# Centred Wv is transposed by DMA instead of by TensorE

## The chip, the cores and the metric

The kernel runs on the 8 cores of one Trainium2 chip. Each core works on one of the eight sequences (8,192 tokens of 1,024 channels), and no core waits for another. The metric is the time of the slowest core in device microseconds; the median of 3 runs is given.

## What is computed

One layer with two halves around the residual x: a linear attention and a gated feed-forward part, each on a layer-normalised input and with a layer-normalised output. Biases, the shapes' names and the other weights' set-up are left out here.

```python
# attention half, per sequence, H = 16 heads of 64
n  = layernorm(x)
q, k, v = heads(n @ Wq + bq), heads(n @ Wk + bk), heads(n @ Wv + bv)
qp = relu(q @ rw) + 1e-6            # rw: 64 x 64 per head
kp = relu(k @ rw) + 1e-6
kv = kp.T @ v                       # summed over all 8192 tokens
out = (qp @ kv) / (qp @ kp.sum(0) + 1e-6)
x  = x + layernorm(out @ Wo + bo)
# feed-forward half, with the token before (x_prev)
n  = layernorm(x)
xr, xk = mu_r*n + (1-mu_r)*n_prev, mu_k*n + (1-mu_k)*n_prev
y  = sigmoid(xr @ W_r.T) * (relu(xk @ W_k.T)**2 @ W_v.T)
x  = x + layernorm(y)
```

## The kernel before, in words

**Phase A** goes over the tokens once, in 64 tiles of 128, to make k, v and the sum kv. The input comes twice: as x (tokens on partitions, float32, loads on SyncE's queue into 8 slots, line 1232) for the mean and the variance, and as xt (channels on partitions, cast to bf16, loads on GpSimd's queue, 512 tokens at a time in two halves, line 1116, three buffers) for the products. TensorE computes K tile u with the weights `WP` and V tile u with `VW`, 16 matmuls of 128x512 each (line 237), and a product that adds tile u to kv (line 268, "kv product"). The layer norm's mean is taken out of the weights instead of the tokens: every weight row is centred. VectorE scales a K tile with 1/std and adds the bias (`k_out`, line 572), and clips it (`k_max`, line 580); ScalarE scales a V tile (`v_out`, line 921). The 1/std of four tiles comes from VectorE's sums and negated means (`x_sum`, `x_neg`, lines 554, 560) and ScalarE's squares, logarithm and exponential (`x_sq`, lines 901, 909, 913). GpSimd adds up kp (`k_add`, line 1134).

**The weights** are brought in before and during this phase, 128 rows at a time ("chunk"): numbers 0 to 7 are Wk, 8 to 15 Wv, 16 to 23 Wq, 24 to 31 Wo. SyncE loads a chunk into one of eight float32 slots (`w_load`, line 1222), ScalarE forms its row means (`w_sum`, line 882), VectorE centres it into one of eight bf16 slots `wc` (`centre`, line 539), TensorE multiplies its eight 128x128 blocks (`fold`, line 226) and VectorE or ScalarE copies the 128x1024 result out of PSUM (`fold_out`, lines 546, 889). For Wk and Wq the factor of `fold` is the block of rw, so that q @ rw and k @ rw become one product. For Wv it is the identity `idn`: the product only transposes the chunk's blocks, since the Wv rows come with the output channels on partitions and `VW` needs the input channels there.

**The order** is written out by hand, engine by engine, and held together by semaphores. PSUM is used as a ring of three pairs of banks; `PLAN` lists who takes the next pair, and `take` waits until the holder three places earlier has been copied out. K tiles 0 to 3 go ahead of V tile 0 (LAG = 3). On TensorE a K tile is followed by two products of Wv chunks, four times over; V tile 0 waits for all eight copies (semaphores feA and feD). SyncE's queue holds x 0 to 3, the eight Wv chunks, x 4 to 7, then one x tile per step; a Wv chunk's load waits until the Wk chunk in the same slot is centred. On ScalarE `v_out(0)` stands behind `x_sq` of tiles 4 to 7. GpSimd loads xt tile 0 at once, tile 1 when chunk 12 has landed, and starts its k_adds when all Wv chunks are centred (semaphore cen at 16); xt tile 2 goes out after the second k_add.

The later transposing transfers of the kernel (`h2_transpose`, line 1250) put a tile of 128 tokens x 1,024 channels in bf16 into the layout with channels on partitions, one per token tile in phase B. TensorE, VectorE and ScalarE start when GpSimd's set-up semaphore `mset` is 1.

## Time and profile before

| | us |
|---|---|
| median of 3 runs (1713.07 to 1717.05) | 1716.37 |
| profiled execution | 1713.64 |
| its span on the slowest core (the eight: 1700.2 to 1711.9) | 1711.9 |
| TensorE matmuls busy in it | 1629.9 (95%) |
| VectorE, ScalarE, GpSimd busy | 1018.1, 935.2, 338.5 |

The profile is of core 2, the slowest. The span runs from the first to the last instruction; the execution's own time is the span and what lies around it, 1.7 us. A busy TensorE is not TensorE at its peak, as a matmul's end is modelled. Times in the timeline are from the span's start; "[3.69 <-DMA RT<-xt]" says that the engine sat idle for 3.69 us and that the load of xt released it. Names: RST are the float32 weight slots, RWC the centred ones (`wc`), RW is `WP`, RV is `VW`, RX the x slots, RT the xt buffers, RRW the blocks of rw, RYF the K and V tiles, RKA the running sum of kp. "SPq" is SyncE's queue. The second figure of a landing row is the time from the issue to the landing. For the DMA engines a share of 1 means that all 16 were busy.

### The profile page before, as it was taken

Reading aid. Unit: us, or ns where it says so; the run is one execution under the profiler, and the core shown is the slowest. Engines: PE = TensorE matmul, PEld = TensorE weight load, DVE = VectorE, ACT = ScalarE, POOL = GpSimd, SP = SyncE. Lnnn points to the kernel's source line nnn. Section 1 sums busy time; section 2 is a strip of 40 time slices with the busy share of each in tenths; the row PEclk is TensorE's granted clock in tenths of the full one; section 3 lists DMA queues with packets and bytes.
Section 4 is the critical chain, followed back from the end, with each engine's and each line's share of the span. In section 5 each row is a group of like instructions: output and inputs, shape, how many; then the busy total and the mean of one; then the engine's idle time right before and its main releaser. Section 6 shows DMA issues by size and latency. Waiting matters only on the chain.

```text
span 1711.9 us, 25242 instructions; the slowest of 8 cores (1700.2 to 1711.9 us)
## 1 busy us (share of the span) xinstructions
PE 1629.9 (95%) x7901; PEld 762.1 (45%) x8060; DVE 1018.1 (59%) x1439; ACT 935.2 (55%) x1620; POOL 338.5 (20%) x220
## 2 busy tenths in 40 slices
PE   2899999998999899999999999999999999999986
PEld 1445444443444344444444444444444444444433
DVE  4644443332324758677586776866768667686683
ACT  3545443332323557666576675756657567575553
POOL 1333443333324210110201101012010120101000
PEclk9999999998999999999999999999999999999998
DMA  9898879779651302432424324244242442423212
GB/s 251 187 261 126 179 141 127 139 113 117 147 86 32 56 7 50 130 87 67 130 50 130 99 56 132 47 129 116 43 132 44 130 126 39 128 42 123 99 26 98
DMA packets 148018, 180.74 MB, mean 106 GB/s; under 512 B 81072, under 2 KB 113840, under 8 KB 147888
## 3 DMA queue, kind: packets, MB, share of 16 engines
q1 hardware_dynamic: 110688, 138.75, 27.2%
q0 software_dynamic: 37200, 40.38, 19.7%
q8 instruction: 67, 1.10, 0.3%
q14 instruction: 63, 0.52, 0.1%
HBM read 168.58 MB, written 33.59 MB: 118 GB/s over the span
## 4 chain that ended last, share of the span: by engine, by line
PE 88%; DMA 4%; DVE 2%; issue 2%; ACT 2%; SPq 0%; DVEq 0%; POOL 0%; ACTq 0%; POOLq 0%
PE PS L237 60%; PE PS L475 12%; PE PS L341 12%; DMA RT<-xt 2%; DMA RX<-x 2%; PE PS L348 2%; PE PS L268 1%; DVE RV L788 1%; ACT junk L1011 1%; DVE RV L779 0%; ACT junk L997 0%; DVE RYF L737 0%; PE PS L410 0%; SPq L1222 0%; DVE RYF L572 0%
## 5 line engine op out<-in xcount | busy, mean ns | idle before, releaser
L475 PE MATMUL PS<-RV,RST 128*128 128x512 bf16 x1002 | 241.4, 382 | 11.6 <-DVE RV L779 8.6
L237 PE MATMUL PS<-RW,RT 128*128 128x512 bf16 x993 | 234.2, 387 | 13.8 <-DMA RT<-xt 10.4
L572 DVE SCALAR_TENSOR_TENSOR RYF<-PS,rstd,RKB 128x1024 bf16<-128x1024 f32 x64 | 82.1, 1283 | 273.2 <-PE PS L237 268.5
L237 PE MATMUL PS<-RV,RT 128*128 128x512 bf16 x1001 | 229.9, 379 | 3.2 <-DVE RV L546 2.1
L921 ACT ACTIVATE RYF<-PS,rstd 128x1024 bf16<-128x1024 f32 x64 | 71.2, 1113 | 286.0 <-PE PS L237 276.9
L237 PE MATMUL PS<-RWC,RW 128*128 128x512 bf16 x1004 | 222.6, 379 | 1.7 <-DVE RYF L737 0.7
L237 PE MATMUL PS<-RST,RV 128*128 128x512 bf16 x1004 | 222.4, 379 | 1.1
L237 PE MATMUL PS<-RWO,RT 128*128 128x512 bf16 x988 | 219.1, 379 | 1.1
L341 PE MATMUL PS<-RT,RWQ 128*128 128x512 bf16 x940 | 209.7, 379 | 1.1
L706 DVE TENSOR_TENSOR RYF<-PS,boB 128x1024 f32<-128x1024 f32 x64 | 78.4, 1225 | 214.5 <-PE PS L237 211.1
L1134 POOL TENSOR_TENSOR RKA<-RKA,RYF 128x1024 f32<-128x1024 f32 x64 | 141.9, 2217 | 290.2 <-DVE RYF L580 273.1
L1149 POOL TENSOR_TENSOR RT<-RT,rB 128x1024 bf16<-128x1024 bf16 x60 | 126.6, 2134 | 328.8 <-DVE RYF L759 275.9
L1116 POOL DMA_DIRECT2D RT<-xt x62 | 47.8, 772 | 581.4 <-PE PS L341 538.1
L475 PEld LDWEIGHTS PS<-RV,RST 128*128 128x128 bf16 x1024 | 100.6, 98 | 133.4 <-issue 15.2
L237 PEld LDWEIGHTS PS<-RWC,RW 128*128 128x128 bf16 x1024 | 100.1, 98 | 121.7 <-issue 1.1
L237 PEld LDWEIGHTS PS<-RV,RT 128*128 128x128 bf16 x1024 | 99.9, 98 | 121.9 <-issue 2.0
L237 PEld LDWEIGHTS PS<-RST,RV 128*128 128x128 bf16 x1024 | 100.2, 98 | 120.8
L237 PEld LDWEIGHTS PS<-RW,RT 128*128 128x128 bf16 x1024 | 98.9, 99 | 123.7 <-issue 21.5
L237 PEld LDWEIGHTS PS<-RWO,RT 128*128 128x128 bf16 x1008 | 98.6, 98 | 119.0
L341 PEld LDWEIGHTS PS<-RT,RWQ 128*128 128x128 bf16 x960 | 93.8, 98 | 112.6
L1090 ACT ACTIVATE RW<-PS 128x1024 bf16<-128x1024 f32 x64 | 65.5, 1023 | 138.9 <-PE PS L237 138.9
L797 DVE TENSOR_SCALAR RW<-PS 128x512 bf16<-128x512 f32 x128 | 88.3, 691 | 74.7 <-PE PS L475 73.2
(115 smaller groups left out, 1914.2 us busy)
## 6 DMA issues: line engine op xcount, KB each, us to landing
RX<-x SPq DMA_DIRECT2D x128, 512.0 KB, 8.5
out<-RYF SPq DMA_DIRECT2D x64, 512.0 KB, 6.4
RT<-xt POOLq DMA_DIRECT2D x62, 512.0 KB, 10.4
RST<-wkT SPq DMA_DIRECT2D x8, 512.0 KB, 15.4
RST<-wvT SPq DMA_DIRECT2D x8, 512.0 KB, 24.5
RST<-wqT SPq DMA_DIRECT2D x8, 512.0 KB, 28.0
RST<-wo SPq DMA_DIRECT2D x8, 512.0 KB, 20.7
rB<-rsd SPq DMA_DIRECT2D x16, 256.0 KB, 3.4
```

The costliest lines, as they stand in the source:

```text
L237: ins = pe.matmul(p[:, half * 512:(half + 1) * 512], lhs(kd), rhs(kd, half), start=(kd == 0), stop=(kd == NCH - 1))
L341: ins = pe.matmul(bank(b), WQ[:, kd, c * 128:(c + 1) * 128], (h1T1 if i == 1 else h1T)[:, kd, :], start=(kd == 0), stop=(kd == NCH - 1))
L348: pe.matmul(bank(b), ksbd[:, c, :], qn[:, c, :], start=True, stop=True).then_inc(sem["pn"], 1)
L475: ins = pe.matmul(bank(b), WF[:, kd, c * 128:(c + 1) * 128], xk[:, kd, :], start=(kd == 0), stop=(kd == NCH - 1))
L572: v.scalar_tensor_tensor(KP[:, u % KPR, :], pair(pair_no("K", u)), rstd[:, u:u + 1], bkB[:, :], OP.mult, OP.add).then_inc(sem["kst"], 1)
L706: v.tensor_tensor(YF[:, s % 2, :], pair(s % 2), boB[:, :], OP.add).then_inc(sem["ye"], 1)
L797: v.tensor_scalar(kact[:, c, :], bank(4 + (2 * c + 2) % 3), 0.0, None, OP.max).then_inc(sem["kr"], 1)
L921: sc.activation(VV[:, u % VR, :], pair(pair_no("V", u)), AF.Copy, scale=rstd[:, u:u + 1]).then_inc(sem["vev"], 1)
L1090: sc.activation(rr[:, s, :], pair(s % 2), AF.Sigmoid).then_inc(sem["sg"], 1)
L1116: g.dma_start(dst[:, hs, :], xtv[:, hs, j * TT:(j + 1) * TT]).then_inc(sem[sm], 16)
L1134: g.tensor_tensor(kac, kac, KP[:, u % KPR, :], OP.add).then_inc(sem["kacc"], 1)
L1149: g.tensor_tensor(buf[:, sl, :], buf[:, sl, :], rB[:, :].unsqueeze(1).broadcast_to([128, 2, TT]), OP.mult).then_inc(sem["h1s"], 1)
```

## The change

The eight products with the identity and their eight copies are gone, and with them `idn` and its set-up. In their place SyncE issues eight transposing DMA transfers, each from a centred chunk `wc[:, c, :]` (128 x 1024, bf16) to the columns of `VW` that the copy wrote. They are counted on a new semaphore `vtr`, 16 each. V tile 0 waits for vtr at 128, and so does the centring of chunk 16, which writes the first slot again. The numbering of the folds closes up: Wq's follow Wk's. On VectorE the centrings of Wv stand in another order, on ScalarE the eight sums follow each other. On SyncE the eight transfers stand behind the Wv loads and ahead of the loads of x 4 to 7; each waits until its chunk is centred.

```diff
-    for m in range(LAG + 1):
-        PLAN.append(("K", m))
-        PLAN += [("F", 8 + 2 * m), ("F", 9 + 2 * m)]
+    PLAN += [("K", m) for m in range(LAG + 1)]
     PLAN.append(("V", 0))
...
                                     wc[:, n % 8, j * 128:(j + 1) * 128],
-                                    idn[:, :] if 8 <= n < 16
-                                    else rwbd[:, n % 8, :],
+                                    rwbd[:, n % 8, :],
...
                 if u == 0:
-                    pe.wait_ge(sem["feA"], 8)
-                    pe.wait_ge(sem["feD"], 8)
+                    pe.wait_ge(sem["vtr"], 128)
...
-                if n >= 8:
+                if 8 <= n < 16:
                     v.wait_ge(sem["fold"], n - 7)
+                elif n == 16:
+                    v.wait_ge(sem["vtr"], 128)
...
-            x_sum(0)
-            for u in range(3):
-                x_sum(u + 1)
+            for u in range(4):
+                x_sum(u)
                 x_neg(u)
-            x_neg(3)
-            for m in range(LAG + 1):
-                centre(8 + 2 * m)
-                centre(9 + 2 * m)
+            for n in range(8, 13):
+                centre(n)
+            k_out(0)
+            centre(13)
+            centre(14)
+            k_max(0)
+            k_out(1)
+            centre(15)
+            k_max(1)
+            for m in range(2, LAG + 1):
                 k_out(m)
-                fold_out(8 + 2 * m, VW)
                 k_max(m)
...
-            for m in range(LAG + 1):
-                w_sum(8 + 2 * m)
-                w_sum(9 + 2 * m)
-                fold_out(9 + 2 * m, VW)
+            for n in range(8, 16):
+                w_sum(n)
...
-            g.memset(idn[:, :], 0.0).then_inc(sem["su"], 1)
...
-            g.affine_select(out=idn[:, :], in_=idn[:, :],
-                            compare_op=OP.not_equal, fill=1.0, base=0,
-                            pattern=[[-1, 128]], channel_multiplier=1
-                            ).then_inc(sem["mset"], 1)
...
             for n in range(8, 16):
                 w_load(n)
+
+            for c in range(NCH):
+                sy.wait_ge(sem["cen"], 9 + c)
+                sy.dma_start(VW[:, :, c * 128:(c + 1) * 128], wc[:, c, :],
+                             transpose=True).then_inc(sem["vtr"], 16)
             for n in range(4, 8):
                 x_load(n)
```

On TensorE, from the products for Wk to V tile 1. Before (products with the identity read `idn`, K tiles write from RW, V tiles from RV):

```order
L226 MATMUL PS<-RRW,RWC 128x128 x64
L284 MATMUL PS<-RRW,RYF 128x128 x8
L237 MATMUL PS<-RW,RT 128x512 x16
L226 MATMUL PS<-idn,RWC 128x128 x16
L237 MATMUL PS<-RW,RT 128x512 x16
L226 MATMUL PS<-idn,RWC 128x128 x16
L237 MATMUL PS<-RW,RT 128x512 x16
L226 MATMUL PS<-idn,RWC 128x128 x16
L237 MATMUL PS<-RW,RT 128x512 x16
L226 MATMUL PS<-idn,RWC 128x128 x16
L237 MATMUL PS<-RV,RT 128x512 x16
L237 MATMUL PS<-RW,RT 128x512 x16
```

and in the changed kernel, up to V tile 1 and the first kv product (L263):

```order
L223 MATMUL PS<-RRW,RWC 128x128 x64
L279 MATMUL PS<-RRW,RYF 128x128 x8
L233 MATMUL PS<-RW,RT 128x512 x64
L233 MATMUL PS<-RV,RT 128x512 x16
L233 MATMUL PS<-RW,RT 128x512 x16
L233 MATMUL PS<-RV,RT 128x512 x16
L263 MATMUL PS<-RYF 128x128 x8
```

The four K tiles now stand together, with nothing between the last of them and V tile 0.

On VectorE, between the negated mean of x 3 and the sums of x 4 in the changed kernel (RWC is written by `centre`, RKB is the K bias, RYF the K tiles):

```order
L534 TENSOR_SCALAR RWC<-RST,wneg 128x1024 x5
L567 SCALAR_TENSOR_TENSOR RYF<-PS,rstd,RKB 128x1024
L534 TENSOR_SCALAR RWC<-RST,wneg 128x1024 x2
L575 TENSOR_SCALAR RYF<-RYF 128x1024
L567 SCALAR_TENSOR_TENSOR RYF<-PS,rstd,RKB 128x1024
L534 TENSOR_SCALAR RWC<-RST,wneg 128x1024
L575 TENSOR_SCALAR RYF<-RYF 128x1024
L567 SCALAR_TENSOR_TENSOR RYF<-PS,rstd,RKB 128x1024
L575 TENSOR_SCALAR RYF<-RYF 128x1024
L567 SCALAR_TENSOR_TENSOR RYF<-PS,rstd,RKB 128x1024
```

Before, two centrings, `k_out`, a copy (L546) and `k_max` stood there four times over. The first `k_out` moved behind the fifth centring, and the eighth centring stands ahead of the third `k_out`.

On SyncE's queue, from the x tiles 0 to 3 on. Before:

```order
L1222 DMA RST<-wkT 128x1024 x8
L1232 DMA RX<-x 128x1024 x4
L1222 DMA RST<-wvT 128x1024 x8
L1232 DMA RX<-x 128x1024 x9
L1222 DMA RST<-wqT 128x1024
```

and in the changed kernel:

```order
L1214 DMA RST<-wkT 128x1024 x8
L1224 DMA RX<-x 128x1024 x4
L1214 DMA RST<-wvT 128x1024 x8
L1265 DMA_TRANSPOSE RV<-RWC 128x8x128 x8
L1224 DMA RX<-x 128x1024 x9
L1214 DMA RST<-wqT 128x1024
```

The loads of x 4 and all that follow it stand behind the eighth transposing transfer.

## Rows read from the trace of the kernel before

**Rows 1.** The page's head and its chain of waits

```profile
span 1711.9 us, 25242 instructions; the slowest of 8 cores (1700.2 to 1711.9 us)
PE 88%; DMA 4%; DVE 2%; issue 2%; ACT 2%; SPq 0%; DVEq 0%; POOL 0%; ACTq 0%; POOLq 0%
```

**Rows 2.** TensorE's timeline: start us, us, engine line operation [idle, releaser]

```profile
40.30 5.71 PE L237 MATMUL PS<-RW,RT 128*128 128x512 bf16 x15 [3.69 <-DMA RT<-xt]
67.52 1.06 PE L226 MATMUL PS<-idn,RWC 128*128 128x128 bf16 x16
70.63 3.40 PE L237 MATMUL PS<-RV,RT 128*128 128x512 bf16 x15 [2.06 <-DVE RV L546]
73.86 3.62 PE L237 MATMUL PS<-RW,RT 128*128 128x512 bf16 x16
80.77 0.61 PE L268 MATMUL PS<-RYF 128*128 128x128 bf16 x8
```

**Rows 3.** ScalarE's timeline, columns as above

```profile
47.31 1.06 ACT L882 ACTIVATE junk<-RST 128x1024 bf16<-128x1024 f32 x1
48.55 1.06 ACT L882 ACTIVATE junk<-RST 128x1024 bf16<-128x1024 f32 x1
77.12 1.15 ACT L901 ACTIVATE junk<-RX,negm 128x1024 bf16<-128x1024 f32 x1
78.99 1.11 ACT L921 ACTIVATE RYF<-PS,rstd 128x1024 bf16<-128x1024 f32 x1
```

**Rows 4.** VectorE's timeline, columns as above

```profile
50.70 1.27 DVE L572 SCALAR_TENSOR_TENSOR RYF<-PS,rstd,RKB 128x1024 bf16<-128x1024 f32 x1
53.02 0.41 DVE L580 TENSOR_SCALAR RYF<-RYF 128x1024 bf16<-128x1024 bf16 x1
54.27 0.75 DVE L539 TENSOR_SCALAR RWC<-RST,wneg 128x1024 bf16<-128x1024 f32 x1 [0.84 <-ACT junk L882]
70.52 2.34 DVE L554 TENSOR_REDUCE xsum<-RX 128x1 f32<-128x1024 f32 x2
```

**Rows 5.** The transposing transfers of h2: ns min/median/max, first and last start; landing

```profile
L1250 SPq DMA_TRANSPOSE RT<-RKB x64: 1232/1233/1832, 579.3 to 1643.3; - x64
DMA to landing us min/median/max: 3.0/3.0/4.4
```

**Rows 6.** Issues and landings: last Wv chunk; x 4 to 11; xt tile 1

```profile
L1222 SPq DMA_DIRECT2D RST<-wvT x1: 2643/2643/2643, 35.3 to 35.3; - x1
DMA to landing us min/median/max: 18.2/18.2/18.2
...
L1232 SPq DMA_DIRECT2D RX<-x x8: 434/1113/2897, 38.0 to 47.7; - x8
DMA to landing us min/median/max: 17.8/20.5/22.6
...
L1116 POOL DMA_DIRECT2D RT<-xt x2: 740/771/802, 49.5 to 50.3; - x2
DMA to landing us min/median/max: 13.3/16.7/20.1
```

**Rows 7.** Stretches: length, busy PE PEld DVE ACT POOL, clock, DMA share, GB/s

```profile
72.00:74.00 2.00, 2.00 (x11) 0.90 (x10) 2.00 (x4) 0.88 (x1) 2.00 (x3) 1.00 0.00 0
644.00:646.00 2.00, 1.95 (x10) 0.90 (x10) 2.00 (x3) 1.82 (x6) 0.00 (x0) 1.00 0.68 131
```

**Rows 8.** The page's DMA queues: packets, MB, share of 16 engines' span

```profile
q1 hardware_dynamic: 110688, 138.75, 27.2%
q0 software_dynamic: 37200, 40.38, 19.7%
```

**Rows 9.** GpSimd's first two k_adds in its timeline

```profile
67.95 4.64 POOL L1134 TENSOR_TENSOR RKA<-RKA,RYF 128x1024 f32<-128x1024 f32 x2 [16.87 <-DVE RWC L539]
```

**Rows 10.** TensorE after a wait at 401 us, and the stretch's clock

```profile
408.08 6.33 PE L237 MATMUL PS<-RW,RT 128*128 128x512 bf16 x16 [6.74 <-DMA RT<-xt]
409.00:410.00 1.00, 1.00 (x4) 0.33 (x3) 0.00 (x0) 0.00 (x0) 0.00 (x0) 0.50 1.00 93
```

More of the change, by code:

```diff
@@ L27 @@
     "su", "mset", "kz", "rwl", "rwc", "bqx", "smc", "bol", "wst0", "wst1", "wst2", "wst3",
-    "wst4", "wst5", "wst6", "wst7", "wsum", "cen", "fold", "feA", "feD",
+    "wst4", "wst5", "wst6", "wst7", "wsum", "cen", "vtr", "fold", "feA", "feD",
     "wrl", "wfl", "wvl", "bkx", "b1", "b1e", "b2", "b2e", "bos", "boc",
@@ L108, in build_program @@
         junk = e(nc.sbuf_tensor("junk", [128, 2, D], BF16))
-        idn = e(nc.sbuf_tensor("idn", [128, 128], BF16))
         ones = e(nc.sbuf_tensor("ones", [128, 128], BF16))
@@ L197, in fold_evicted @@
             if n >= 16:
-                return sem["feA"], 8 + n - 15
+                return sem["feA"], 4 + n - 15
             return (sem["feA"] if n % 2 else sem["feD"]), n // 2 + 1
@@ L289, in tensor @@
                 k_a(m)
-                fold(8 + 2 * m)
-                fold(9 + 2 * m)
             v_a(0)
@@ L338, in q_chunk @@
                     if i == 0:
-                        pe.wait_ge(sem["feA"], 16)
+                        pe.wait_ge(sem["feA"], 12)
                 for kd in range(NCH):
@@ L887, in fold_out @@
                 c = n % 8
-                sc.wait_ge(sem["fold"], n + 1)
+                sc.wait_ge(sem["fold"], n + 1 if n < 8 else n - 7)
                 sc.activation(dst[:, :, c * 128:(c + 1) * 128],
@@ L1104, in gpsimd @@
             g.memset(lneps[:, :], LNEPS).then_inc(sem["su"], 1)
-            g.wait_ge(sem["su"], 5)
+            g.wait_ge(sem["su"], 4)
             g.memset(maskbd[0:64, 0:64], 1.0).then_inc(sem["su"], 1)
-            g.memset(maskbd[64:128, 64:128], 1.0).then_inc(sem["su"], 1)
-            g.wait_ge(sem["su"], 7)
-            g.affine_select(out=idn[:, :], in_=idn[:, :],
-                            compare_op=OP.not_equal, fill=1.0, base=0,
-                            pattern=[[-1, 128]], channel_multiplier=1
-                            ).then_inc(sem["mset"], 1)
+            g.memset(maskbd[64:128, 64:128], 1.0).then_inc(sem["mset"], 1)
             def xt_load(j, dst, sm):
@@ L1121, in gpsimd @@
             xt_load(0, XT[0], "xt0")
+            g.wait_ge(sem["mset"], 1)
             g.memset(kac, 0.0).then_inc(sem["kz"], 1)
@@ L1174, in gpsimd @@
                     if n == 0:
-                        g.wait_ge(sem["fold"], 24)
+                        g.wait_ge(sem["fold"], 16)
                     if n == 4:
```

## The prediction

> **What bounds the kernel now.** I read the chain of waits of the whole span first: TensorE is 88% of it [rows 1], so the end moves when TensorE starts its unbroken run earlier or later, or when it is held up inside it. Next comes TensorE's timeline of the first 81 us. The reader should see a broken stretch (K matmuls and identity products with gaps, 40.30 to 68.6) and, from the first V tile at 70.63, an unbroken one: V tile 0, K tile 4, V tile 1, and at 80.77 the kv product of tile 0 [rows 2]. I use 80.77 as the measuring point: what the change adds or takes before it goes through to the end unless a later wait absorbs it.
>
> What could hold the point 80.77? Its product needs v_out(0) on ScalarE, and that stands in program order behind the squares of x tiles 4 to 7. ScalarE squares tile 7 at 77.12 and starts v_out(0) at 78.99, done at 80.10 [rows 3]. So there are two paths, 0.7 us apart: TensorE's own work from 70.63, and the load of x tiles 4 to 7 with its statistics. Before the change the second starts at 70.52, when VectorE is through with centring and copies [rows 4].
>
> **What the change removes.** 64 products with the identity (a pair of blocks, 16 of them, took 1.06 us [rows 2]), about 4.2 us of TensorE, and eight copies of 1,024 columns out of PSUM, four on each of ScalarE and VectorE, about a microsecond each by the like of the k_out row [rows 4]. All lie ahead of 70.6. They are worth something only if V tile 0 starts earlier. The gpsimd memset and affine_select that go cost under 0.5 us and only bring the first xt load forward; K tile 0 starts the chain that ScalarE's squares hold anyway, so I count nothing.
>
> **When the transposes can be issued.** ScalarE's sums of Wv start at 47.31 and come every 1.24 us (48.55 less 47.31) [rows 3], without the copies between them now. The sum of chunk 12 ends at 47.3 + 5 x 1.24 = 53.5, that of chunk 15 at 57.2. VectorE: centre 12 to 54.4 (0.75 each), k_out(0) 1.28 to 55.7, centres 13 and 14 to 57.2, k_max 0.41, k_out(1) to 58.9, centre 15 to 59.6 [rows 4]. The last transpose is issued at about 59.7. Alone, one of this very shape lands 3.0 us after its issue, with 1.23 us on the queue [rows 5]: V tile 0 could start at 62.7. This is the optimistic bound, 7.9 us ahead of 70.63.
>
> **What they meet on the DMA engines.** The 64 transposes of the trace run with nothing else in flight. These eight do not. The last Wv chunk lands at 35.3 + 18.2 = 53.5; x tile 11 lands at 47.7 + 22.6 = 70.3, and the second half of xt tile 1 at 50.3 + 20.1 = 70.4 [rows 6]. So after 53.5 the slowest engine needs 16.9 us for eight x loads (tiles 4 to 11) and xt 1. Now eight transposes stand ahead of those x loads. What does one cost? In 644 to 646 us one transpose is all there is: share 0.68 of 2.00 us, 131 GB/s, that is 262 KB in 1.36 us of all engines [rows 7]. Eight are 10.9 us. An x load costs, by its queue's average, 27.2% x 1711.9 / 138.75 MB x 0.524 MB = 1.76 us, eight 14.1. xt 1 is, by its queue's average, 19.7% x 1711.9 / 40.38 MB x 1.05 MB = 8.8 us, which would leave 16.9 - 8.8 = 8.1 for the eight x loads [rows 8]. These are the two ends. So the last transpose, put where those eight loads were, lands at 70.4 + 10.9 - 14.1 = 67.2 to 70.4 + 10.9 - 8.1 = 73.2. GpSimd adds a little: its k_adds now start at 59.6 instead of 67.95, so that xt 2 is issued near 59.6 + 4.64 = 64.2 [rows 9] and takes part of the engines from about 66 on. I take 72.0.
>
> One page speaks against this size: the Trainium skill, Advanced Engine Details and Errata, section X-Bar Transpose (TRN2), says that transposing DMAs are as fast as plain ones and gives 350 to 400 GB/s. By it eight would need about 5.6 us instead of 10.9. The row above shows 193 GB/s within the busy part, so I keep 1.36. Another page, VectorE: DVE Perf Modes, section Rules for kernel authors, advises TensorE for a 128x128 transpose if PSUM is an acceptable destination; by it the products would stay, and this sum agrees in sign.
>
> **V tile 0 and the clock.** K tile 3 needs k_out(0) at 55.7 and ends near 59.2. Then TensorE has nothing until the last transpose. A wait of 6.74 us at 401 to 408 was followed by sixteen matmuls at a granted clock of 0.50 (1.2 GHz) that took 6.33 us [rows 10]; at 2.4 GHz sixteen take 3.62, and tiles follow each other every (80.77 - 73.86) / 2 = 3.45 [rows 2]. That is 2.7 more. Here the wait is longer still. So V tile 0 runs 72.1 to 72.1 + 3.45 + 2.7 = 78.3, K tile 4 to 81.7, V tile 1 to 85.2. The measuring point moves from 80.77 to 85.2: +4.4 us.
>
> **The x tiles.** x 4 to 7 wait on the same queue behind the last transpose. Four loads of 1.76 after 72.0 land tile 7 at 79.0. From there: sum 1.2, negated mean 0.3, square 1.34, logarithm and exponential 0.5, v_out(0) 1.1 = 4.4 us [rows 3, 4], so 83.5. That is 1.7 us short of 85.2, and hidden. Should the transposes be quick (V tile 0 at 63), this path becomes the later one: x loads are issued only from 61 on, in before from 38.0 [rows 6]. The margin between the two paths, 0.7 us before, stays thin whichever leads.
>
> **What comes later.** x tiles 8 to 11, xt 2 and the Wq chunks follow later than before by the 10.9 us of added transfer, less an idle stretch that can take them: the engines were at 0.00 in 72 to 74 us [rows 7]. I expect the backlog to end before K tile 8 needs xt 2; priced at 0 to +2 us, I take 0.5. The wait at 401 to 408 is set by a slow xt load issued relative to TensorE's progress; it moves along.
>
> **Sum.** +4.4 + 0.5 = +5 us. The profiled execution took 1713.64 with a span of 1711.9, that is 1.7 us around it; it would come to 1718.6. The median of the three runs, 1716.37, lies 2.7 above that execution; the forecast is 1716.4 + 5.0 = 1721.4.
>
> **Rivals.**
> - Faster. The transposes are 256-byte pieces that slip between the xt pieces and cost nobody anything; place: the engines between 53.5 and 63. V tile 0 starts at 62.7 to 64, ends by 70, V tile 1 by 77; x 7 lands by 70, v_out(0) is done at 74.5. Point 76 to 77: -4 to -5 us, 1712. For it: each alone is only 1.36 us. Against: no load of that stretch landed in under 13.3 us [rows 6], and xt 1 is in it. It decides if the last transpose lands before 66.
> - No change. Transposes at twice the speed of the row, or few collisions: V tile 0 at 67, V tile 1 ends 67 + 6.2 + 6.9 = 80.1; or V tile 0 early but x 7 landing at 75 to 77, v_out(0) done 79.5 to 81.5. Point within 1.5 us of 80.77: 1715 to 1718. The page on X-Bar transposes above leads here. Both paths being close speaks for it.
> - Much slower. With xt 1 beside them the loads of x 4 to 11 took 17.8 to 22.6 us to land [rows 6]. If each transpose piece waits for an xt piece of xt 1 and again of xt 2, the last one lands with xt 2's first half, near 77 to 79: V tile 0 at 78, point at 91: +10 us, 1726. For it: contention is what all loads here show. Against: it would need the full weight of xt 2.
> - The change not doing what it says isn't likely: the transfer is the same operation as the later ones.
>
> **How the numbers follow.** Forecast case (+2 to +8) 0.46, much slower (+8 to +14) 0.16, no change (-2 to +2) 0.22, faster 0.16. About 0.3%, 5.1 us, is what a measurement of this kernel can tell from no change. Slower by more than that: half the forecast case plus all of the much slower, 0.39, taken as 0.40; faster by more: nearly all of its case, 0.13, since its 4 to 5 us need only the 0.5 us of the first xt load on top; the rest, 0.47, is within. The forecast's own range is 1718 to 1725. The range for 8 in 10 reaches into both rivals: 1711.5 to 1729.
>
> **What would show it.** In the new timeline: the last transpose's issue at 59 to 61 and its landing (72; under 66 and the faster rival holds; over 76 and the slower one). The eight landings against 3.0 us. V tile 0's start and whether its sixteen matmuls take 6.2 or 3.5 us. x tile 7's landing at 79, v_out(0) done at 83.5, kv product 0 at 85.2. If V tile 0 starts before 65 and the kv product after 80, the x tiles were the bound and my order of the two paths is wrong. If the point moves as said but the end does not, a later wait absorbed it.

## The result and the profile after

The changed kernel is slower. Over twelve runs each its median is 1725.70 us against 1717.28 of the kernel before, 8.4 us more. Five of the 24 runs took 4 to 17% longer, with a lower granted clock on the cores of one die where the cores are on record; the ratio is taken without them and is 1.0048, with a 95% interval of 1.0033 to 1.0063 (medians without them: 1724.30 and 1716.71). The forecast was 1721.4, slower by 5; its range of 1711.5 to 1729 holds the time. The size lies at the border of the forecast case (+2 to +8) and the rival "much slower" (+8 to +14), and the mechanism at work was mostly the latter's.

The page of the profiled execution, of its slowest core, core 3 (span 1722.3; before 1711.9 [rows 1]):

```profile
span 1722.3 us, 25246 instructions; the slowest of 8 cores (1709.4 to 1722.3 us)
PE 1631.8 (95%) x7996; PEld 757.0 (44%) x7996; DVE 1013.1 (59%) x1435; ACT 931.9 (54%) x1616; POOL 339.0 (20%) x218
PE 84%; DMA 7%; ACT 2%; DVE 2%; SPq 2%; issue 2%; DVEq 0%; POOL 0%; ACTq 0%; POOLq 0%
```

TensorE is as busy as before, and its share of the chain fell from 88% to 84%. The time is in waits. TensorE's timeline of the start, columns as in rows 2:

```profile
39.39 11.92 PE L233 MATMUL PS<-RW,RT 128*128 128x512 bf16 x48 [4.86 <-DMA RT<-xt]
54.23 3.61 PE L233 MATMUL PS<-RW,RT 128*128 128x512 bf16 x16 [2.92 <-DVE RYF L567]
78.92 5.71 PE L233 MATMUL PS<-RV,RT 128*128 128x512 bf16 x16 [21.08 <-DMA RV<-RWC]
84.47 3.62 PE L233 MATMUL PS<-RW,RT 128*128 128x512 bf16 x16
87.93 3.62 PE L233 MATMUL PS<-RV,RT 128*128 128x512 bf16 x16
95.12 0.61 PE L263 MATMUL PS<-RYF 128*128 128x128 bf16 x8 [3.58 <-ACT RYF L920]
```

This answers to rows 2. V tile 0 starts at 78.92 instead of 70.63, after 21.08 us without work, and the kv product of tile 0 comes at 95.12 instead of 80.77. The two kernels' profiles have different slowest cores, so I also took the mean over all eight. V tile 0: 70.5 before, 78.4 after. Kv product: 80.8 before (80.3 to 81.2), 92.7 after (89.3 to 96.2). The measuring point moved by 11.9 us.

Where is the last transpose? The transposing transfers of Wv (columns: ns on the queue min/median/max, first and last start), and below them the seventh and the eighth alone:

```profile
L1265 SPq DMA_TRANSPOSE RV<-RWC x8: 1232/2914/9045, 48.0 to 73.4; - x8
DMA to landing us min/median/max: 3.2/8.6/14.2
...
L1265 SPq DMA_TRANSPOSE RV<-RWC x1: 9045/9045/9045, 64.2 to 64.2; - x1
DMA to landing us min/median/max: 13.6/13.6/13.6
...
L1265 SPq DMA_TRANSPOSE RV<-RWC x1: 3356/3356/3356, 73.4 to 73.4; - x1
DMA to landing us min/median/max: 5.4/5.4/5.4
```

Three things are to be seen against rows 5. The landing takes 8.6 us in the middle and up to 14.2, not 3.0. SyncE's queue itself is held up: issuing the seventh took 9.05 us, so the eighth, whose chunk was centred at 57.6, went out at 73.4 and landed at 78.8. And everything behind it in that queue goes out later still. On VectorE (the last centring, then the sums of x 4 and 5) and on ScalarE (the square of x 7, then v_out(0)):

```profile
56.85 0.74 DVE L534 TENSOR_SCALAR RWC<-RST,wneg 128x1024 bf16<-128x1024 f32 x1
82.55 1.22 DVE L549 TENSOR_REDUCE xsum<-RX 128x1 f32<-128x1024 f32 x1 [20.02 <-DMA RX<-x]
86.52 1.22 DVE L549 TENSOR_REDUCE xsum<-RX 128x1 f32<-128x1024 f32 x1 [2.74 <-DMA RX<-x]
```

```profile
92.00 1.15 ACT L900 ACTIVATE junk<-RX,negm 128x1024 bf16<-128x1024 f32 x1
93.86 1.11 ACT L920 ACTIVATE RYF<-PS,rstd 128x1024 bf16<-128x1024 f32 x1
```

VectorE waits 20 us for x tile 4. ScalarE's square of x 7 comes at 92.00 instead of 77.12, v_out(0) at 93.86 instead of 78.99 [rows 3], and TensorE's kv product waits 3.58 us for it.

The DMA engines meanwhile (columns as in rows 7):

```profile
42.00:50.00 8.00, 8.00 (x38) 3.56 (x37) 3.32 (x6) 6.80 (x13) 1.15 (x2) 1.00 0.74 195
70.00:76.00 6.00, 0.00 (x0) 0.00 (x0) 0.00 (x0) 0.00 (x0) 0.00 (x0) 0.50 1.24 175
```

In 42 to 50 us, where the x loads used to be, the engines were at 0.74. In 70 to 76 they are over-full by their records and move 175 GB/s. What they do there can be counted in the trace's packet records; the pieces of xt are 1 KB each at the destination, those of a transpose 256 bytes. Core 3, pieces started in each stretch on all 16 engines together (stretches in which both queues had much to do, and two without xt):

```
us       transposing pieces   xt pieces
54-56          313               314      xt tile 1
56-58          121               116
58-60          229               231
62-64         1989                 0      no xt in flight
68-70          124               130      xt tile 2
70-72          217               220
72-74          308               305
76-78         1622                11      xt 2 through
```

In these stretches there is one transposing piece for each xt piece. At that rate a transpose of 1,024 pieces needs as long as 1,024 xt pieces, and that is an entire xt tile. Without xt about a thousand pieces start per microsecond. One for one is the most that the transposes got, not a rule that holds everywhere. On core 3 itself, 66 to 68 us has 35 of them to 108 of xt. While the middle 800 pieces of an xt tile went out, cores 3 and 7 started 785 to 813 transposing pieces. Beside xt 1 core 4 started 767 and the other five 244 to 388; beside xt 2 cores 5 and 6 started 777 and 698 and the other four 307 to 352. What holds them below one for one is not shown.

**Where the other 3.5 us went.** The point moved by 11.9 us, the time by 8.4. Adding up each core's waits of TensorE for an xt load behind the measuring point gives, as a mean over the cores, 2.5 us before and 1.6 after. The mean span rose from 1705.0 to 1715.6, by 10.6. So the mean span is the measuring point, plus those waits, plus a rest: 1705.0 - 80.8 - 2.5 = 1621.7 before and 1715.6 - 92.7 - 1.6 = 1621.3 after. So 0.9 of the 3.5 us are shorter waits for xt, and 0.4 the rest. The other 2.2, between 10.6 and 8.4, do not come from the slowest core: in the profiled executions it rose by 10.4 (1711.9 to 1722.3), as much as the mean. Most of it (1.7) is the chance of single executions: before, the profiled execution lies 3.6 us below its kernel's median, and after, 1.9. The sum will be used for all runs below.

### The profile page after: what moved, and what is told of

Its sections match the earlier page's. It is cut to its first block, busy times and chain, and to the rows that moved or that the text cites. A ratio compares the mean times of both kernels' runs of the same rounds, so it can differ in the third digit from the quotient of the medians.

```text
span 1722.3 us, 25246 instructions; the slowest of 8 cores (1709.4 to 1722.3 us)
## 1 busy us (share of the span) xinstructions
PE 1631.8 (95%) x7996; PEld 757.0 (44%) x7996; DVE 1013.1 (59%) x1435; ACT 931.9 (54%) x1616; POOL 339.0 (20%) x218
## 4 chain that ended last, share of the span: by engine, by line
PE 84%; DMA 7%; ACT 2%; DVE 2%; SPq 2%; issue 2%; DVEq 0%; POOL 0%; ACTq 0%; POOLq 0%
PE PS L233 56%; PE PS L468 12%; PE PS L334 12%; DMA RT<-xt 4%; DMA RX<-x 2%; SPq L1265 2%; PE PS L341 2%; PE PS L263 1%; DVE RV L787 1%; ACT junk L1008 1%; ACT junk L994 0%; DVE RV L778 0%; ACT junk L900 0%; DVE RYF L736 0%; SPq L1214 0%
## 5 line engine op out<-in xcount | busy, mean ns | idle before, releaser
L233 PE MATMUL PS<-RV,RT 128*128 128x512 bf16 x1024 | 233.5, 381 | 21.1 <-DMA RV<-RWC 21.1
L705 DVE TENSOR_TENSOR RYF<-PS,boB 128x1024 f32<-128x1024 f32 x64 | 78.4, 1225 | 213.5 <-PE PS L233 211.7
L1087 ACT ACTIVATE RW<-PS 128x1024 bf16<-128x1024 f32 x64 | 65.5, 1024 | 139.1 <-PE PS L233 139.1
## 6 DMA issues: line engine op xcount, KB each, us to landing
RST<-wqT SPq DMA_DIRECT2D x8, 512.0 KB, 10.9
```

Source lines behind the costliest of these rows:

```text
L233: ins = pe.matmul(p[:, half * 512:(half + 1) * 512], lhs(kd), rhs(kd, half), start=(kd == 0), stop=(kd == NCH - 1))
L705: v.tensor_tensor(YF[:, s % 2, :], pair(s % 2), boB[:, :], OP.add).then_inc(sem["ye"], 1)
L1087: sc.activation(rr[:, s, :], pair(s % 2), AF.Sigmoid).then_inc(sem["sg"], 1)
```

## The experiments

Four theories are at stake. P: the transposes are late because their pieces take turns with xt's, one for one at best. Q: only the sum of engine time counts. R: the late x tiles are the bound. Y (formed later): the start is held by xt tile 1, whatever happens to Wv. "V0" is the start of V tile 0 and "point" the kv product of tile 0, both means over the eight cores of the profiled execution; "xt waits" as above.

```
kernel                            ratio to before (95%)     V0     point  xt waits  mean span  rest
before                            1                         70.5   80.8    2.5      1705.0     1621.7
changed                           1.0048 (1.0033-1.0063)    78.4   92.7    1.6      1715.6     1621.3
x 4-7 first                       1.0139 (1.0121-1.0158)    91.2  103.6    4.4      1730.3     1622.3
xt 2 after                        1.0060 (1.0038-1.0083)    72.0   89.4    4.4      1719.0     1625.2
plain, 2 KB pieces                1.0026 (1.0010-1.0041)    66.3   85.0    2.4      1711.5     1624.1
plain, 256-byte pieces            1.0078 (1.0056-1.0100)    79.2   93.1    6.8      1723.3     1623.4
xt 1 and 2 after                  1.0139 (1.0121-1.0157)    64.3  103.4    3.7      1729.2     1622.1
xt 1 early                        1.0076 (1.0056-1.0096)    79.3   92.7    6.5      1724.0     1624.8
xt 1 early, xt 2 after x 7        1.0072 (1.0055-1.0090)    69.9   84.8    6.5      1715.3     1624.0
xt 1 early, x 4-7 on ScalarE      1.0112 (1.0090-1.0135)    85.9   98.3    9.7      1732.1     1624.1
no transfer                       1.0013 (1.0002-1.0024)    59.3   82.3    6.0      1711.3     1623.0
plain 2 KB, x 4-7 first           1.0048 (1.0030-1.0066)    75.4   87.9    4.3      1714.9     1622.7
plain 256 bytes, x 4-7 first      1.0080 (1.0064-1.0096)    81.7   94.4    6.6      1724.3     1623.3
no transfer, xt 1 early           0.9987 (0.9978-0.9997)    59.8   77.5    1.9      1701.4     1622.0
```

The rest is 1621.3 to 1625.2 in all fourteen, so differences of under 4 us are not explained by it. In "xt 1 and 2 after" K tile 4's long wait lies ahead of the point and is not among the xt waits. The ratios are of the timed runs, the other columns of one execution; a kernel's later xt waits can differ between executions, and they are not predicted by any theory here.

### Is it the pieces, or the transposition?

Two kernels replace the transposing transfer by a plain one of the same bytes. First in 2 KB pieces:

```diff
-                sy.dma_start(VW[:, :, c * 128:(c + 1) * 128], wc[:, c, :],
-                             transpose=True).then_inc(sem["vtr"], 16)
+                sy.dma_start(VW[:, c, :], wc[:, c, :]
+                             ).then_inc(sem["vtr"], 16)
```

> Changed kernel, with each of the eight transfers a plain one from wc to VW with one piece of 2 KB per partition: the same bytes, no transposition (left out: the transposition of Wv). Theory P (the number of pieces decides): 128 pieces a transfer, 8 per DMA engine, have few turns to wait for; the eighth lands within 4 us of its issue, V tile 0 starts at 61 to 64, the kv product at 77 to 80, the time is 0.997 to 1.000 of before. Rival S (any transfer put there is late because the queue and the engines are full): V tile 0 after 70, the kv product after 87, the time 1.003 or more.

V0 66.3, point 85.0, ratio 1.0026. The transfers on core 7, the slowest of this run:

```profile
L1265 SPq DMA_DIRECT2D RV<-RWC x8: 465/555/2584, 49.9 to 59.5; - x8
DMA to landing us min/median/max: 4.4/8.5/9.6
```

The queue is hardly held up (0.56 us in the middle), but the last lands 8 us after its issue, not within 4. V0 came 12 us earlier than with transposes, though later than the 61 to 64 that P gave, and the point stayed above 80: all cores waited for v_out(0), by 2.9 to 8.7 us, as x 4 to 7 then met xt 2. The time, 1.0026, is above P's 1.000 and below rival S's 1.003. So fewer pieces bring the transfers over sooner, as P says, and R holds behind it: the late x tiles are the next bound.

Then in the same 256-byte pieces as the transpose, to the same places:

```diff
-                sy.dma_start(VW[:, :, c * 128:(c + 1) * 128], wc[:, c, :],
-                             transpose=True).then_inc(sem["vtr"], 16)
+                sy.dma_start(VW[:, :, c * 128:(c + 1) * 128],
+                             wc[:, c, :].rearrange("p (j f) -> p j f", j=NCH)
+                             ).then_inc(sem["vtr"], 16)
```

> Changed kernel, with each of the eight transfers a plain one cut in the same 256-byte pieces as the transpose, to the same columns of VW, but without transposition (left out: the transposition of Wv). Theory P: 1,024 pieces a transfer take turns with the xt pieces as the transposed ones do; the eighth lands at 75 to 80 us, the time is 1.004 to 1.006 of before. Rival T (it is the transposition that is slow or is held apart beside other transfers): the eighth lands before 68 and the kv product comes before 85.

V0 79.2 and point 93.1, the changed kernel's 78.4 and 92.7 within a microsecond. The count of pieces shows the same pattern on core 3 (70 to 72 us: 221 against 220); over the cores the plain pieces came to 457 to 1,313 beside the middle 800 of an xt tile. P stands, rival T falls: in this place a transposing transfer is no slower than a plain one cut as finely. The ratio, 1.0078, is above P's 1.006; the profile puts that into later xt waits of 6.8 us.

One more reading has to be weighed, Q's: small pieces also cost the engines more time. By the packet records from 46 to 95 us, the eight transfers took 15.1 to 18.2 us of all 16 engines as transposes, 10.3 to 11.0 as plain 256-byte pieces and 5.8 to 5.9 as 2 KB pieces (the records of full engines add up to shares above 1, so these are rough). The engine time does not give the starts of V tile 0 by itself. From plain 256-byte to 2 KB pieces it falls by 5 us and V tile 0 comes 12.9 earlier; from transposes to plain 256-byte pieces it also falls by over 5 in the mean and V tile 0 comes no earlier. So Q alone fails, but part of the 12 us may be its share.

### Out of the way of xt

The load of xt 2 held until the transposes have landed:

```diff
                 if u == 1:
+                    g.wait_ge(sem["vtr"], 128)
                     xt_load(2, XT[2], "xt2")
```

> Changed kernel, with GpSimd's load of xt tile 2 held until all eight transposes have landed. Theory P: once xt tile 1 is through, at about 62 us, the transposes have the engines to themselves; the eighth lands at 65 to 68, V tile 0 starts there, and the kv product of tile 0, which waits for x tiles 4 to 7 issued after it, comes at 82 to 85 instead of 92.7; time 1.001 to 1.002 of before. Rival Q (only the sum of engine time counts, 1.36 us a transpose and 2.8 to 8.8 us for each xt tile): the eighth lands at 70 to 73 and the kv product comes at 87 to 90; time about 1.004 of before.

V0 72.0: 6.4 us gained, but here and at the point (89.4) the numbers are Q's, not P's. P's arithmetic was at fault in the expectation: only about two of the eight are through when xt 1 is (64 us on core 0), and six more follow at 1.3 us each. The gain did not reach the time. x tiles 4 to 7, behind the last transpose, came so late that every core waited for v_out(0), by 1.6 to 7.8 us, and the later xt waits, all of them after 290 us and none for xt 2, rose to 4.4. Ratio 1.0060, not distinguishable from the changed kernel's.

Both xt tiles held:

```diff
-            g.wait_ge(sem["wst4"], 32)
+            g.wait_ge(sem["vtr"], 128)
             xt_load(1, XT[1], "xt1")
```

> Changed kernel, with GpSimd's load of xt tile 1 (and with it tile 2, behind it in program order) held until all eight transposes have landed. Theory P (the transposes are late only because their pieces take turns with xt pieces): alone they keep up with their issue, one per 1.3 us; the eighth lands at 60.5 to 64 and V tile 0 starts there. K tile 4 then waits for xt 1, which takes to about 71 to 74; the kv product of tile 0 comes at 79 to 84, the time is 0.999 to 1.003 of before. Rival U (eight transposes in a row are slow by themselves, at 3 us each): the eighth lands after 70 and the time is above 1.006.

The transposes on core 7, and TensorE's timeline behind them:

```profile
L1265 SPq DMA_TRANSPOSE RV<-RWC x8: 1232/1262/2566, 49.3 to 60.1; - x8
DMA to landing us min/median/max: 3.1/3.2/5.1
```

```profile
63.33 3.61 PE L233 MATMUL PS<-RV,RT 128*128 128x512 bf16 x16 [2.54 <-DMA RV<-RWC]
91.51 6.03 PE L233 MATMUL PS<-RW,RT 128*128 128x512 bf16 x16 [24.57 <-DMA RT<-xt]
```

This settles the cost of a transpose alone beside the end of the Wv loads: 1.26 us on the queue, landing in 3.2, the eighth out at 60.1. V0 63.3 here, 64.3 in the mean. P's number holds within 1.3 us (the eighth landed at 63.0 to 65.3, where it gave 60.5 to 64), rival U falls. But what was won was lost twice over: K tile 4 waits 24.57 us for xt 1. The time missed its expectation by far (1.0139 against at most 1.003): I had reckoned 10 us for xt 1, but it shared the engines about one for one with the x and Wq loads (core 7, 84 to 88 us: 224 xt pieces, 198 of 4 KB) and took 28.

The load of xt 1 issued sooner, in the half-empty stretch:

```diff
-            g.wait_ge(sem["wst4"], 32)
+            g.wait_ge(sem["wst0"], 32)
             xt_load(1, XT[1], "xt1")
```

> Changed kernel, with GpSimd's load of xt tile 1 issued when the first Wv chunk has landed (about 43 us) instead of the fifth (49), so that it runs in the half-empty stretch of 42 to 50 us. Theory P: xt 1 is through by 56 to 58, the transposes run alone from there until xt 2 starts at about 66; the eighth lands at 63 to 67, V tile 0 starts there, x tile 7 lands at 70 to 74 and the kv product comes at 77 to 83; time 0.998 to 1.003 of before. Rival Q (the sum of engine time alone): xt 1 only takes its time from earlier idle, the eighth lands at 70 or later, kv product after 87, time above 1.004.

No gain: V0 79.3. xt 1 was issued at 45.1 and its pieces ran to 60 all the same, and the transposes that were left then met xt 2 from 66 on. P missed. Q's bounds hold (eighth landing at 70 or later, kv product after 87, time above 1.004), though they are open upwards and name no landing near 79. The turns with xt 2 explain that landing afterwards; P's timing did not foresee it. With xt 2 held as well:

```diff
+                    g.wait_ge(sem["xl7"], 16)
                     xt_load(2, XT[2], "xt2")
```

> As the run with xt tile 1 issued early, and with the load of xt tile 2 also held until x tile 7 has landed. Theory P: x tiles 4 to 7 take turns with nobody; x tile 7 lands at 67 to 70, the kv product of tile 0 comes at 75 to 79, and the time is 0.996 to 0.999 of before, faster than both kernels. Rival V (what is won at the start is given back at K tile 8, which needs xt 2, now issued near 68 instead of 72.5 in before but with more loads beside it): a wait for xt of 5 us or more after 90 us, time 1.000 or more.

V0 69.9, point 84.8: 8 us better than the changed kernel at the point, though 6 to 10 worse than expected. And K tile 8 waits for xt 2 on every core, by 2.6 to 6.4 us; rival V had said 5 or more, and four cores reach that. On core 0:

```profile
113.58 4.89 PE L233 MATMUL PS<-RW,RT 128*128 128x512 bf16 x16 [6.36 <-DMA RT<-xt]
```

Ratio 1.0072. The waits at K tile 8, 4.6 us in the mean, take the larger part of the 7.9 gained at the point; another 2.7 stand in the rest and are not accounted for.

### The x tiles ahead

```diff
+            for n in range(4, 8):
+                x_load(n)
             for c in range(NCH):
                 sy.wait_ge(sem["cen"], 9 + c)
...
-            for n in range(4, 8):
-                x_load(n)
```

> Changed kernel, with the loads of x tiles 4 to 7 issued ahead of the eight transposing transfers instead of behind them. Theory P (the small pieces of the transposes take turns one for one with the larger pieces of xt tiles 1 and 2, so the eighth lands only when both are through, near 78 us): landing of the eighth stays at 76 to 79, V tile 0 starts there, v_out(0) is no longer waited for, and the kv product of tile 0 moves from a mean of 92.7 us over the cores to about 90.5; time 0.998 to 1.000 of the changed kernel, about 1.004 of before. Rival R (the late x tiles are the bound): the kv product comes back to 81 to 84 and the time to that of before.

Both theories missed. V0 went to 91.2, and the ratio to 1.0139. The x tiles were in time now (no core waited for v_out(0)), but the transposes fell 13 us further back. In 56 to 62 us the DMA engines moved little. On core 4:

```profile
56.00:62.00 6.00, 5.13 (x15) 1.93 (x16) 5.89 (x9) 1.66 (x4) 2.07 (x1) 0.72 0.40 35
```

Share 0.40, 35 GB/s, while transposes, xt 1 and x loads were all issued; over the eight cores 0.29 to 0.78 and 35 to 91 GB/s. Two further kernels looked at this. The same order with plain 256-byte pieces:

```diff
+            for n in range(4, 8):
+                x_load(n)
             for c in range(NCH):
                 sy.wait_ge(sem["cen"], 9 + c)
-                sy.dma_start(VW[:, :, c * 128:(c + 1) * 128], wc[:, c, :],
-                             transpose=True).then_inc(sem["vtr"], 16)
-            for n in range(4, 8):
-                x_load(n)
+                sy.dma_start(VW[:, :, c * 128:(c + 1) * 128],
+                             wc[:, c, :].rearrange("p (j f) -> p j f", j=NCH)
+                             ).then_inc(sem["vtr"], 16)
```

> Changed kernel with the eight transfers as plain 256-byte pieces (left out: the transposition of Wv) and behind the loads of x tiles 4 to 7. With transposing transfers in this place V tile 0 started at 89 to 93 and the time was 1.014. Theory W (a transposing transfer holds the engines until the slowest has caught up with the x loads ahead of it; a plain one doesn't): V tile 0 starts at 76 to 82, the time is 1.003 to 1.009 of before. Rival: the pieces' number alone made it, V tile 0 at 88 or later and time above 1.011.

V0 81.7 and 1.0080, inside theory W's numbers. In the same stretch the engines are busy, here on core 5, and on all cores with a share of 1.02 to 1.10 and 138 to 182 GB/s:

```profile
56.00:62.00 6.00, 3.51 (x16) 1.35 (x14) 5.89 (x9) 1.26 (x4) 2.33 (x2) 0.99 1.05 138
```

The two kernels differ in the transposition alone, and V0 by 9.5 us. x tile 7 landed at 59.8 to 65.1 us in both; the first transfer behind it landed at 62.0 to 63.8 as a plain one and at 68.8 to 71.9 as a transposing one. So a transposing transfer behind unfinished x loads does cost extra, beyond its pieces. And x 4 to 7 on ScalarE's queue (with xt 1 early):

```diff
             fold_out(7, WP)
+            for n in range(4, 8):
+                sc.dma_start(xslot(n), xsv[:, n, :]
+                             ).then_inc(sem["xl%d" % n], 16)
...
-            g.wait_ge(sem["wst4"], 32)
+            g.wait_ge(sem["wst0"], 32)
...
-            for n in range(4, 8):
-                x_load(n)
```

> As the run with xt tile 1 issued early, and with the loads of x tiles 4 to 7 issued from ScalarE's queue at about 38 us instead of from SyncE's behind the transposes. In the run that had x tiles ahead of the transposes on the same queue the eighth landed at 88 to 92. Theory W (a transpose goes on only when the slowest of the 16 engines has done the x loads ahead of it in the same queue, so the other 15 stand still): on another queue the x loads share instead of blocking, the eighth lands at 66 to 72, v_out(0) is not waited for, the kv product comes at 79 to 85, the time is 0.999 to 1.003 of before. Rival X (the engines, not the queue, are what holds them): the eighth lands after 80 as with one queue, time above 1.008.

V0 85.9, not 66 to 72; ratio 1.0112. Rival X's numbers came, but the run does not decide between the two, as it moved the Wv loads as well. On core 0 (x 4 to 7; the last two Wv chunks; the eighth centring of Wv):

```profile
L930 ACTq DMA_DIRECT2D RX<-x x4: 381/698/936, 35.4 to 37.5; - x4
DMA to landing us min/median/max: 9.6/13.8/16.3
...
L1217 SPq DMA_DIRECT2D RST<-wvT x2: 2737/3501/4265, 32.8 to 35.6; - x2
DMA to landing us min/median/max: 27.5/27.9/28.3
...
64.79 0.74 DVE L534 TENSOR_SCALAR RWC<-RST,wneg 128x1024 bf16<-128x1024 f32 x1
```

x 7 had landed at 53.8, less than 3 us after the first transpose went out at 51.1. The last Wv chunk, which had shared the engines with the x loads, landed at 35.6 + 27.5 = 63.1 instead of 52 to 55, so that the eighth chunk was centred at 65.5 instead of 58 to 59 as in the changed kernel. The first transpose, behind the Wv loads in SyncE's queue, landed at 68.1. That fits W's part about the queue, with Wv loads in the place of x loads, but does not prove it, as xt 1 was in flight until 67.8 as well. Shown is what transposes cost behind x loads in one queue; whether another queue would free them, and whether they wait for the slowest of the 16 engines, stays open. The order with plain 2 KB pieces behind the x tiles:

```diff
+            for n in range(4, 8):
+                x_load(n)
             for c in range(NCH):
                 sy.wait_ge(sem["cen"], 9 + c)
-                sy.dma_start(VW[:, :, c * 128:(c + 1) * 128], wc[:, c, :],
-                             transpose=True).then_inc(sem["vtr"], 16)
-            for n in range(4, 8):
-                x_load(n)
+                sy.dma_start(VW[:, c, :], wc[:, c, :]
+                             ).then_inc(sem["vtr"], 16)
```

> Changed kernel with the eight transfers as plain 2 KB pieces (left out: the transposition of Wv) and behind the loads of x tiles 4 to 7. Theory Y: with few pieces and x tiles on time only the transfers' wait behind x tile 7 in the same queue is left (it landed at 64 in before); V tile 0 starts at 65 to 69, K tile 4 after xt 1, the kv product at 78 to 82, no wait for v_out(0); time 0.998 to 1.002 of before. Rival: as with transposes ahead of x (the kv product after 88, time above 1.005) if any transfer behind the x loads is blocked.

V0 75.4, point 87.9, 1.0048: no wait for v_out(0), but even coarse pieces lie 9 us later behind the x loads than ahead of them. The expectation missed by 6 us or more at V tile 0 and the point; both the point and the ratio fell just short of the rival's bounds (88 and 1.005). Seven of the eight transfers had landed by 68.0 us on every core, the eighth only at 72.6 to 77.2; why it hung stays open.

### What could be won at all

The eight transfers left out, x 4 to 7 where they were before, V tile 0 waiting for the centring alone:

```diff
-                    pe.wait_ge(sem["vtr"], 128)
+                    pe.wait_ge(sem["vtr"], 1)
+                    pe.wait_ge(sem["cen"], 16)
...
-                    v.wait_ge(sem["vtr"], 128)
+                    v.wait_ge(sem["vtr"], 1)
...
+            g.memset(RV2, 0.0).then_inc(sem["vtr"], 1)
...
-            for c in range(NCH):
-                sy.wait_ge(sem["cen"], 9 + c)
-                sy.dma_start(VW[:, :, c * 128:(c + 1) * 128], wc[:, c, :],
-                             transpose=True).then_inc(sem["vtr"], 16)
```

> Changed kernel without the eight transfers (left out: Wv; VW is filled with zeros by GpSimd at the start, V tile 0 waits for the eighth centring, and x tiles 4 to 7 are loaded right behind the Wv chunks as in before). This is the most that any way of bringing Wv over for nothing could give. Theory Y (the start is held by the load of xt tile 1, which lands near 70 on the slowest DMA engine, as soon as V tile 0 is not): V tile 0 starts at 59 to 61, K tile 4 waits for xt 1 until 69 to 71, the kv product of tile 0 comes at 76 to 79 and the time is 0.996 to 0.999 of before, 2 to 5 us. Rival Z (TensorE's products and the eight copies were the cost): V tile 0 and K tile 4 run through from 60, the kv product comes at 71 to 74, the time is below 0.996.

TensorE on core 6, and the load of xt 1:

```profile
59.22 3.61 PE L233 MATMUL PS<-RV,RT 128*128 128x512 bf16 x16
73.47 6.25 PE L233 MATMUL PS<-RW,RT 128*128 128x512 bf16 x16 [10.64 <-DMA RT<-xt]
79.55 3.62 PE L233 MATMUL PS<-RV,RT 128*128 128x512 bf16 x16
...
411.81 6.04 PE L233 MATMUL PS<-RW,RT 128*128 128x512 bf16 x16 [8.23 <-DMA RT<-xt]
```

```profile
L1108 POOL DMA_DIRECT2D RT<-xt x2: 750/921/1092, 51.1 to 52.2; - x2
DMA to landing us min/median/max: 13.5/17.3/21.2
```

V tile 0 starts at 59.22, and then K tile 4 waits 10.64 us for xt 1, whose second half lands at 52.2 + 21.2 = 73.4. It also starts at the low clock: 6.25 us for sixteen matmuls. The mean point is 82.3, later than the 80.8 of before, and the time is 1.0013 (1.0002 to 1.0024) of before. Y's mechanism stands (V0 at 59 to 61, the wait for xt 1), its size does not: xt 1 landed 2 to 3 us later than I took from the trace, the low clock was left out, and the later xt waits rose to 6.0. Z falls. This is the main finding: in this order of the loads, even for nothing, the removal of the identity products and their copies would not have made the kernel faster. It is not a strict ceiling, as the loads of xt moved with it: over the eight cores xt 1 was issued 1.1 us later than before and landed 2.4 later, and xt 2 went out at 63.4 instead of 72.5, since the eighth centring, for which GpSimd's k_adds ahead of it wait, ended at 58 to 60 instead of 67 to 68.

The same with the load of xt 1 issued sooner:

```diff
-            g.wait_ge(sem["wst4"], 32)
+            g.wait_ge(sem["wst0"], 32)
             xt_load(1, XT[1], "xt1")
```

> As the run without the eight transfers (left out: Wv, zeros in VW), and with xt tile 1 issued when the first Wv chunk has landed (about 44 us) instead of the fifth (50). In the run without transfers V tile 0 started at 59 and K tile 4 then waited for xt 1 until 72 to 73. Theory Y (the DMA engines' order is what holds the start, once Wv is not): xt 1 lands at 62 to 66, K tile 4 starts there, the kv product of tile 0 comes at 73 to 77 instead of 82.3, the time is 0.994 to 0.998 of before. Rival Q (xt 1 and x 4 to 7 share an engine time that is only shifted about): x tile 7 or xt 1 lands after 70 all the same, kv product at 79 or later, time 0.999 or more.

With xt 1's load also issued at 44.5 the point comes at 77.5 and the time is 0.9987 (0.9978 to 0.9997) of before: 2 us, for a kernel without Wv. Y is right in sign (4.8 us at the point), but every one of its ranges is missed by a little: xt 1 landed at 68.3 in the mean instead of 62 to 66, the point is 0.5 above its 77, the ratio 0.0007 above its 0.998. What the kernel before would gain from an earlier xt 1 was not run. No kernel with all of Wv's work in it beat the one before.

## Why the prediction was right or wrong, step by step

- **The measuring point.** Right: with the later xt waits it accounts for the mean span of all fourteen kernels within 4 us, over points from 77.5 to 103.6.
- **The removed work is worth nothing by itself.** Right, and more strongly than said: the run without transfers was not faster (1.0013). I had named V tile 0 as the gate and not seen that K tile 4's need of xt 1 (landed at 70.4 [rows 6]) stood right behind; the optimistic bound and the faster rival both let K tile 4 start near 67 to 70, which the rows excluded or nearly so. Of idn's set-up I had said under 0.5 us; the first xt load went out 0.65 us sooner (3.02 instead of 3.67).
- **The issue times.** The centring was timed well: 57.6 on this core against 59.6. The issue was not: I let the queue take 1.23 us for each transfer, and it took up to 9.05. The eighth went out at 73.4 instead of 59.7. This is the first step that failed. The rows had its sign: SyncE's x loads of 38 to 48 us took up to 2.9 us on the queue [rows 6].
- **The price of a transpose.** 1.36 us of all engines [rows 7] is right for one alone: with both xt tiles held they kept up with 1.26 us each. The sum in which it stood was wrong. The last was to land at 72.0 and landed at 78.8. Two of its terms were too small: beside xt the eight took 15.1 to 18.2 us of the engines by the packet records, not 10.9, and xt 2, which I let take "part of the engines", came in before they were through and went out whole ahead of the last 1,800 to 2,962 of their 8,192 pieces, since the pieces take turns. The rival "much slower" had this mechanism and put V tile 0 at 78, the point at 91 and the time at 1726; they came at 78.4, 92.7 and 1725.7. I think that it should have had the greater chance: x loads landing in 17.8 to 22.6 us beside xt [rows 6] could have been read as shared turns, and a transpose has eight times their pieces.
- **Transposing against plain, and DMA against TensorE.** In V tile 0's start, a transposing transfer ahead of the x tiles equals a plain one in 256-byte pieces (78.4 against 79.2), loses 12 us to one in 2 KB pieces (66.3), and behind x loads loses 9.5 to 256-byte pieces (91.2 against 81.7). The Trainium skill, Advanced Engine Details and Errata, section X-Bar Transpose (TRN2), says that transposing DMAs are as fast as regular ones; only the first of these comparisons agrees. Taking the transposition off TensorE made this kernel 0.48% slower. The Trainium skill, VectorE: DVE Perf Modes, section Rules for kernel authors, has TensorE as the way to transpose 128x128 where PSUM may be the destination; the sign agrees.
- **The clock.** Right in kind, a little too dear: 5.71 us for the sixteen matmuls of V tile 0 on this core, 4.95 to 6.51 over the cores, against 3.45 + 2.7 = 6.15 taken; granted 0.50 in 70 to 76.
- **The order of the two paths.** Wrong. v_out(0) was to be ready 1.7 us ahead; seven of eight cores waited for it, by 0.7 to 3.6 us. Behind the last transpose the four x loads took 10.2 us, not 7.0: x 7 landed at 89.0 on this core, not at 79.0.
- **What comes later.** I gave +0.5. The point moved by 11.9 and the time by 8.4, so 3.5 are missing behind the point: 0.9 in shorter waits for xt, most of the others the chance of single executions. Two errors of opposite sign, the point 7.5 us too early and this, brought the forecast within 4.3 us of the time. That closeness is luck.

## What to carry to other kernels

Before a step is taken off an engine, look at what else the next tile waits for: a load that lands in the same microsecond makes the gain zero, whatever it costs to get it. A DMA transfer that is cut into many small pieces should be priced beside the transfers in flight by its pieces, not by its bytes, and every load behind it in its queue priced as late as its last issue. Measure the ceiling first: a kernel that leaves the step out costs one run, and here it would have shown before the work that nothing was to be won with the loads in this order.

## What the runs showed of the hardware that I had not expected

- Pieces of two queues can take turns one for one, whatever their size: 217 transposing pieces of 256 bytes against 220 xt pieces in 2 us on core 3, and the same for plain pieces (221 to 220). On other cores the transposing ones got less (244 to 388 beside 800 of xt 1). The small ones then move 54 KB in 2 us, against 497 KB without xt.
- The queue of SyncE blocks on issue: up to 9.05 us for a transpose that takes 1.23 when the engines are free.
- Transposing transfers behind unfinished x loads in the same queue leave the engines little used (on core 4 a share of 0.40 and 35 GB/s in 56 to 62 us), where plain ones of the same pieces do not (on core 5, 1.05 and 138 GB/s). What they wait for stays open.
- A piece of 256 bytes costs more engine time per byte than one of 2 KB, also from on-chip memory to on-chip memory: for the same 2 MB, plain, 10.3 to 11.0 us of all engines against 5.8 to 5.9.
- What sets the later waits for xt near 300 and 400 us, 1.6 to 9.7 us in the mean, stays open as well. They differ from kernel to kernel by as much as the change itself. (In "xt 1 early, xt 2 after x 7" 4.6 of its 6.5 are K tile 8's.)
